# MLP items whole in one slot, rope cosines read from SBUF, and rope outputs turned back in row tiles, in a four-layer transformer

**Profile.** The page is one execution under the profiler, slowest core; times in us unless marked ns, Lnnn a source line. Parts: engine busy times, 40 slices in busy tenths (PEclk is TensorE's granted clock), DMA queues, the critical chain, the costliest instruction groups (busy, mean ns, idle before and its releaser), DMA issues.

```text
span 809.5 us, 24195 instructions
## 1 busy us (share of the span) xinstructions
PE 723.9 (89%) x10088; PEld 595.2 (74%) x10088; DVE 481.2 (59%) x820; ACT 446.9 (55%) x948; POOL 342.5 (42%) x569
## 2 busy tenths in 40 slices
PE   5988878879999999999999999999999878887775
PEld 4766656658887877888888888888888767666554
DVE  4768855537667667666535545555554657886430
ACT  3657766554545355546566446445745546766561
POOL 5253533759788877778411200111020332423211
PEclk9989999989999999999999999999999999999897
DMA  9320000000000020000002000000000000000000
GB/s 331 135 106 2 2 2 2 2 2 2 2 2 3 2 87 21 2 2 2 2 2 106 2 2 2 2 2 2 2 4 1 2 2 2 3 3 2 9 7 13
DMA packets 5675, 17.72 MB, mean 22 GB/s; under 512 B 1472, under 2 KB 3776, under 8 KB 4800
## 3 DMA queue, kind: packets, MB, share of 16 engines
q1 hardware_dynamic: 5568, 16.18, 5.4%
HBM read 15.65 MB, written 0.52 MB: 20 GB/s over the span
## 4 chain that ended last, share of the span: by engine, by line
PE 76%; DVE 10%; ACT 6%; issue 5%; POOL 3%; DMA 0%; ACTq 0%; POOLq 0%; DVEq 0%
PE ps L1145 9%; PE ps L1326 9%; PE ps L1263 8%; PE ps L1264 7%; PE ps L1304 7%; PE ps L1174 6%; DVE top L957 5%; PE ps L1112 5%; PE ps L1199 5%; PE ps L1131 4%; PE ps L1121 4%; PE ps L1212 4%; DVE shifted L970 3%; PE ps L1288 2%; PE ps L1160 2%
## 5 line engine op out<-in xcount | busy, mean ns | idle before, releaser
L739 ACT ACTIVATE probsT<-ps 128x512 f32<-128x512 f32 x216 | 122.0, 596 | 251.2 <-PE ps L1174 247.0
L957 DVE TENSOR_REDUCE top<-ps 128x8 f32<-128x1024 f32 x128 | 156.4, 1222 | 47.9 <-PE ps L1112 36.7
L608 POOL TENSOR_TENSOR var_eps<-mean_var,epsilon 128x2 f32<-128x2 f32 x48 | 9.4, 195 | 346.5 <-DVE mean_var L913 346.5
L970 DVE TENSOR_TENSOR shifted<-ps,top 128x1024 f32<-128x1024 f32 (+1 forms) x128 | 141.2, 1103 | 4.4
L1038 DVE TENSOR_TENSOR xs<-ps,xs 128x256 f32<-128x256 f32 x48 | 20.3, 424 | 146.7 <-PE ps L1326 108.0
L666 POOL TENSOR_TENSOR qk<-unrotated,small_sb 128x512 f32<-128x512 f32 x64 | 80.5, 1277 | 43.7 <-ACT unrotated L835 43.7
L1174 PE MATMUL ps<-small_sb,shifted 64*128 64x64 f32 x2048 | 92.2, 231 | 0.1
L1174 PEld LDWEIGHTS ps<-small_sb,shifted 64*128 64x128 f32 x2048 | 77.8, 143 | 12.5 <-issue 2.0
L1145 PEld LDWEIGHTS ps<-v,probsT 128*64 128x64 f32 x2048 | 65.3, 137 | 28.4 <-issue 19.2
L1263 PE MATMUL ps<-hT,wide_w 128*128 128x256 f32 x256 | 82.2, 403 | 1.1 <-ACT probsT L739 1.0
L1145 PE MATMUL ps<-v,probsT 128*64 128x65 f32 x2048 | 73.8, 224 | 8.9 <-issue 5.9
(11 more groups left out here) (118 smaller groups left out, 1331.2 us busy)
## 6 DMA issues: line engine op xcount, KB each, us to landing
wide_w<-weights_dram SPq DMA_DIRECT2D x4, 2048.0 KB, 8.6
w_sb<-weights_dram SPq DMA_DIRECT2D x3, 512.0 KB, 11.8
wide_w<-mod_w_dram SPq DMA_DIRECT2D x1, 1408.0 KB, 10.8
small_sb<-small_dram SPq DMA_DIRECT2D x1, 1233.5 KB, 7.8
w_sb<-weights_dram SPq DMA_DIRECT2D x4, 256.0 KB, 11.8
w_sb<-weights_dram SPq DMA_DIRECT2D x1, 768.0 KB, 13.9
xs<-x_dram SPq DMA_DIRECT2D x4, 128.0 KB, 3.2
out_dram<-xs SPq DMA_DIRECT2D x4, 128.0 KB, 1.8
```

Source lines behind the costliest of these rows:

```text
L739: nc.scalar.activation(probsT[PROBS_AT[n]][:, :, HALF * half:HALF * half + HALF], ring(("turned", n, half)).rearrange("p (j n) -> p j n", ...
L957: nc.vector.tensor_reduce(top[k % 2][:].rearrange("p (h b) -> p h b", h=banks), score_blocks(n), AX.X, ALU.max, negate=True).then_inc(top_ ...
L970: nc.vector.tensor_tensor(shifted[k % 2][:, 0:some * each, :].rearrange("p (h b) m -> p h b m", b=each), score_blocks(n)[:, 0:some], top[k ...
```

**Starting point.**

| what | before |
|---|---|
| median of 3 runs | 811.32 us |
| profiled execution, its time / its span | 811.59 us / 809.5 us |
| TensorE matmul busy | 723.9 us (89%) |
| VectorE busy | 481.2 us (59%) |
| ScalarE busy | 446.9 us (55%) |
| GpSimd busy | 342.5 us (42%) |
| chain that ended last, by engine | PE 76%, DVE 10%, ACT 6%, issue 5%, POOL 3% |

**Task.**

```python
for layer in layers:
    h = ln(x) * (1 + scale1) + shift1
    x = x + attend(h @ Wq, h @ Wk, h @ Wv) @ Wo + bo          # layer 1: rope(q), rope(k)
    h = ln(x) * (1 + scale2) + shift2
    x = x + attend(h @ Wq2, ctx @ Wk2, ctx @ Wv2) @ Wo2 + bo2  # layer 1: ctx normalized, rope; layer 3: ctx @ W_ctx + b_ctx
    h = ln(x) * (1 + scale3) + shift3
    x = x + gelu(h @ W1 + b1) @ W2 + b2                        # layer 2: (a * gelu(g)) @ W2, a and g halves of h @ W1 + b1
# rope: even' = even * cos - odd * sin ; odd' = even * sin + odd * cos
# attend: softmax(q k^T / sqrt(d)) v, head by head
```

**Modification.**

- An up projection and its gelu are done in one slot everywhere, straight from PSUM. Of the last three MLP items the up projections come at slots 128, 132 and 133 and the down projections at 131, 134 and 134; the last scores are those of slot 127. The last copies of heads and outputs there go from ScalarE to VectorE.
- The product with the cosines reads the copy of q and k in SBUF, not PSUM; the PSUM bank is awaited through that copy.
- The outputs of rope slots are turned back in two halves of 64 rows, right behind the turn of the shifted scores, as those of the other wide layer are.
- A normalization is (x - mean) * rstd in one instruction, without the two small products ahead of it.
- The simulation that assigns the places has three engines' times instead of one, and a whole MLP item (not a half) decides whether ScalarE shifts a quarter of the scores.

```diff
-def up_slot(i, half=0):
-    at = attention_out_slot(i - PAIRS) + (3 if GLU[layer_of(i)] else 2)
-    return at + half if in_halves(i) else at
-
-
-def in_halves(i):
-    at = attention_out_slot(i - PAIRS) + 2
-    return not GLU[layer_of(i)] and at in QUAD and is_narrow(QUAD[at][0])
+
+
+TAIL_UP = {ITEMS - 3: SLOTS, ITEMS - 2: SLOTS + 4, ITEMS - 1: SLOTS + 5}
+TAIL_DOWN = {ITEMS - 3: SLOTS + 3, ITEMS - 2: SLOTS + 6, ITEMS - 1: SLOTS + 6}
+
+
+def up_slot(i):
+    return TAIL_UP.get(i, attention_out_slot(i - PAIRS) + (3 if GLU[layer_of(i)] else 2))
 
 
 def down_slot(i):
-    return up_slot(i, 1) + (2 if in_halves(i) else 1)
+    return TAIL_DOWN.get(i, up_slot(i) + 1)
...
-    return n in NARROW_NO and not any(half == 1 or not in_halves(i) for i, half in ups_at(n - 1))
+    return n in NARROW_NO and not ups_at(n - 1)
 
 
 def back_early(n):
 
-    return n in PLAIN_NO and n + 2 in PLAIN_NO
+    return n in WIDE_NO and n + 2 in WIDE_NO
...
+LAST, LAST_ITEM = max(QUAD), max(NARROW_ITEMS)
...
-                    return by_cos_ready, 2 * ROPE_NO[i] + key[2] + 1
+                    return unrotated_ready, 2 * ROPE_NO[i] + key[2] + 1
...
-                nc.gpsimd.tensor_tensor(minus_rstd[p][:], rstd[p][:], minus_one[:], ALU.mult).then_inc(minus_ready, 1)
-                pool.wait_ge(minus_ready, k + 1)
-                nc.gpsimd.tensor_tensor(offset[p][:], mean_var[p][:, :, 0], minus_rstd[p][:],
-                                        ALU.mult).then_inc(offset_ready, 1)
-                pool.wait_ge(offset_ready, k + 1)
                 if i >= PAIRS:
 
                     pool.wait_ge(normT_ready, NORMT_NO[i - PAIRS] + 1)
                 for b in range(NB):
-                    last = nc.gpsimd.tensor_scalar(normed[p][:, b, :], xs[p][:, b, :], rstd[p][:, b:b + 1],
-                                                   offset[p][:, b:b + 1], ALU.mult, ALU.add)
+                    last = nc.gpsimd.tensor_scalar(normed[p][:, b, :], xs[p][:, b, :], mean_var[p][:, b, 0:1],
+                                                   rstd[p][:, b:b + 1], ALU.subtract, ALU.mult)
                 last.then_inc(normed_ready, 1)
...
-                if n in PLAIN_NO:
-                    for half in range(2):
-                        dst = oT[e % 2][:, 2 * q:2 * q + 2, :].rearrange("p g (b h n) -> p h (g b) n", b=NB, n=HALF)[:, half]
-                        nc.scalar.copy(dst, ring(("back", n, half))[:, 0:W].rearrange("p (j n) -> p j n", n=HALF)
-                                       ).then_inc(oT_ready, 1)
-                else:
-                    nc.scalar.copy(oT[e % 2][:, 2 * q:2 * q + 2, :], ring(("back", n, 0)).rearrange("p (g c) -> p g c", g=2)
+                for half in range(2):
+                    dst = oT[e % 2][:, 2 * q:2 * q + 2, :].rearrange("p g (b h n) -> p h (g b) n", b=NB, n=HALF)[:, half]
+                    nc.scalar.copy(dst, ring(("back", n, half))[:, 0:W].rearrange("p (j n) -> p j n", n=HALF)
                                    ).then_inc(oT_ready, 1)
 
-            def gelu(i, half):
+            def gelu(i):
                 e, layer = MLP_ITEM[i], layer_of(i)
-                for u in range(F // 2):
-                    f = F // 2 * half + u
-
-                    act.wait_ge(up_projected, F * e + (f + 1 if GLU[layer] else F // 2 * (half + 1)))
+                for f in range(F):
+                    u, half = (f, 0) if GLU[layer] else divmod(f, 2)
+
+                    act.wait_ge(up_projected, F * e + (f + 1 if GLU[layer] else 2 * (u + 1)))
                     if f == 0 and e >= 2:
 
                         act.wait_ge(out_projected, OUT_NO[MLP_ITEMS[e - 2]] + 1)
                     at = (layer * 2 + GLU[layer]) * F + f
                     bias = small_part("h_b")[:, at:at + 1]
                     if GLU[layer]:
-                        nc.scalar.activation(gate[e % 2][:, f, :], ring(("up", i, half, u))[:, W:2 * W], GELU[layer],
+                        nc.scalar.activation(gate[e % 2][:, f, :], ring(("up", i, u))[:, W:2 * W], GELU[layer],
                                              bias=bias).then_inc(gate_ready, 1)
                     else:
-                        nc.scalar.activation(hidden[e % 2][:, f, :], ring(("up", i, half, 0))[:, u * W:(u + 1) * W],
-                                             GELU[layer],
-                                             bias=bias).then_inc(hidden_ready, 1)
-
-            def take_up(i, half):
-
-                e, c, layer = MLP_ITEM[i], HALVES_MLP[i], layer_of(i)
-                act.wait_ge(up_projected, F * e + F // 2 * (half + 1))
-                if half == 0 and e >= 2:
-
-                    act.wait_ge(out_projected, OUT_NO[MLP_ITEMS[e - 2]] + 1)
-                for u in range(F // 2):
-                    f = F // 2 * half + u
-                    at = layer * 2 * F + f
-                    nc.scalar.activation(hidden[e % 2][:, f, :], ring(("up", i, half, 0))[:, u * W:(u + 1) * W], ACT.Identity,
-                                         bias=small_part("h_b")[:, at:at + 1]).then_inc(up_copied, 1)
-                if half == 1:
-                    act.wait_ge(up_copied, F * c + F)
-                    nc.scalar.activation(hidden[e % 2][:], hidden[e % 2][:], GELU[layer]).then_inc(hidden_ready, F)
+                        nc.scalar.activation(hidden[e % 2][:, f, :], ring(("up", i, u))[:, half * W:(half + 1) * W],
+                                             GELU[layer], bias=bias).then_inc(hidden_ready, 1)
...
-                    take_back8(i)
+                    if i != LAST_ITEM:
+                        take_back8(i)
                 if n in SHARED_NO:
                     shift_last(n)
                 if n - 1 in QUAD:
                     exponents(n - 1, 1)
                 if back_early(n - 2):
                     take_back(n - 2)
-                if pair_end(n - 2):
+                if pair_end(n - 2) and n - 2 != LAST:
                     copy_heads8(n - 2)
...
+            def copy_last_heads8():
+
+                dve.wait_ge(heads_ready, QUAD_NO[LAST] + 1)
+                dve.wait_ge(o8_turned, PAIR_NO[LAST] - 1)
+                nc.vector.tensor_copy(heads8[PAIR_NO[LAST] % 2][:], ring(("heads8", LAST))[:, 0:W]).then_inc(last_heads8_copied, 1)
+
+            def take_last_back8():
+                e = ATT_ITEM[LAST_ITEM]
+                dve.wait_ge(back8_turned, NARROW_ITEM[LAST_ITEM] + 1)
+                dve.wait_ge(out_projected, OUT_NO[ATT_ITEMS[e - 2]] + 1)
+                nc.vector.tensor_copy(oT[e % 2][:, 0, :], ring(("back8", LAST_ITEM))[:, 0:W]).then_inc(last_oT8_ready, 1)
...
                     nc.vector.tensor_tensor(by_cos[k % 2][:, j, :].rearrange("p (j n) -> p j n", n=P),
-                                            ring(("qk", m, j)).rearrange("p (j n) -> p j n", n=P), cos,
+                                            unrotated[k % 2][:, j, :].rearrange("p (j n) -> p j n", n=P), cos,
                                             ALU.mult).then_inc(by_cos_ready, 1)
...
+                if n - 2 == LAST:
+                    copy_last_heads8()
+                if LAST_ITEM in back8_at(n):
+                    take_last_back8()
...
-            def mlp_up(i, half):
+            def mlp_up(i):
                 s, p = divmod(i, PAIRS)
                 layer = layer_of(i)
-                if half == 0:
-                    pe.wait_ge(weights_loaded[s], 16)
-                    pe.wait_ge(hT_ready, NORMT_NO[i] + 1)
-                for u in range(F // 2):
-                    f = F // 2 * half + u
-
-                    if GLU[layer] or u == 0:
-                        dst = await_place(("up", i, half, u))
+                pe.wait_ge(weights_loaded[s], 16)
+                pe.wait_ge(hT_ready, NORMT_NO[i] + 1)
+                for f in range(F):
+
+                    u, half = (f, 0) if GLU[layer] else divmod(f, 2)
+                    dst = ring(("up", i, u)) if half else await_place(("up", i, u))
                     for j in range(2 if GLU[layer] else 1):
-                        at = j if GLU[layer] else u
+                        at = j if GLU[layer] else half
                         last = mm(dst[:, at * W:(at + 1) * W], weight(s, "w1")[:, (j * F + f) * P:(j * F + f + 1) * P], hT[p][:],
                                   start=True, stop=True)
                     last.then_inc(up_projected, 1)
...
-                halves = 2 if n in PLAIN_NO else 1
-                dst = [await_place(("back", n, half)) for half in range(halves)]
+                dst = [await_place(("back", n, half)) for half in range(2)]
                 pe.wait_ge(o64_ready, k + 1)
-                N = P // halves
                 for g in range(2):
                     for b in range(NB):
-                        for half in range(halves):
-                            rows = slice(N * half, N * half + N)
-                            last = nc.tensor.transpose(dst[half][:, (NB * g + b) * N:(NB * g + b + 1) * N],
```

(99 more changed lines are left out.)

25 lines of the change are left out of this document (5 added, 20 removed).

**Predicted.** TensorE was taken to bound the two middle layers, and waits through ScalarE and TensorE's queue order the narrow layers and tail. Sum: 811 - 8 (tail) - 2 (whole items, normalization) - 4 (rope) = 797 us, between 785 and 811.

**After the run.** The edit saved 2.7% of the run time.

The changed kernel takes 786.38 us (median of 4 runs, 785.71 to 789.49) beside 808.79 us for the kernel before in the same comparison: a ratio of 0.9725, 95% interval 0.9666 to 0.9784. The profiled execution has a span of 784.3 us (809.5 before); TensorE's mean granted clock over it is 0.991 (0.966 before).

A forecast was written before the change was run, and what follows sets the result against it.

The forecast's parts named there:

- The tail: Behind the last scores: moving MLP products behind the last attention item or into its waits saves 8 us.
- Items whole in narrow slots and the shorter normalization: Narrow slots: three other MLP items made whole, plus the shorter normalization, give perhaps 2 us.
- Rope: Rope layer: turning back in row tiles saves 8 us at most; 4 us left, against the cosine product's two SBUF operands.
- the 0.25 us per slot of the row tiles: Rope slots: turning back takes 0.35 us in row tiles instead of 0.60, in 32 slots 8 us at most.
- The rival: Rope slots: cosine and sine products exclude each other, costing 22 us against 14 saved: 819 us; chance one in ten.
- Banks freed by the copy help a little: Rope layer: banks freed by the copy instead of the cosine product help a little; no separate size given.

**Why the prediction was right, and where its sum was wrong.**

The kernel before takes 808.8 us in this comparison and the changed kernel 786.4 us, a ratio of 0.9725. The main cause is in the narrow layers, in three parts of nearly one size, each measured by putting it back alone: MLP items whole in one slot (796.2 us with three of them in halves again, 9.8 us), the outputs of narrow items turned back ahead of the application of probabilities (795.9 us with the old order, 9.5 us), and the last MLP items behind the last scores (795.1 us with the old places, 8.7 us). No run with one of these put back was below 793.4 us and none of the changed kernel above 789.5, so each part is clear of noise, though not which is the largest. Together they are 28.0 us; the rope layer took back about 7 us. This is no exact division of the 22.4 us, since the parts depend on each other.

Much of the gain goes along with TensorE's clock, which the prediction leaves out. By the mean granted clock (0.966 of 809.5 us, 0.991 of 784.3 us) TensorE ran at 1.2 GHz for about 55 us before and 14 us after, all of it before row maximum 34 or behind row maximum 96; it was busy for 49.7 and 13.6 us of this time. A down projection of 16 matmuls took 2.02 us at 2.4 GHz and 3.75 us at 1.2 GHz in the kernel before:

```profile
803.06 3.75 PE L1212 MATMUL ps<-w_sb,hidden 128*128 128x128 f32 x16 [1.02 <-ACT hidden L784]
```

So the 36.1 us less are worth at most 36.1 x (1 - 2.02 / 3.75) = 16.7 us, an estimate that takes all of them to lie on the chain. In the one wait that was followed up the clock fell while TensorE was already idle; how the rest of the gain divides into waits and clock was not measured.

The prediction, 797 us with a range of 785 to 811, had the direction and the range, but three of its terms were wrong, with errors of either sign: two gains missed, and a loss taken for a gain. That the time lies within the range, 1.4 us above its lower end, is in part luck: the loss made up for some of the missed gains.

- **The tail: 8 us predicted, 6.4 to 8.7 us measured.** The mechanism was read rightly from the page before: a gelu's table loads in front of exponents, and 6.8 us of MLP products in front of the last attention item.
- **Items whole in narrow slots and the shorter normalization: 2 us predicted, 9.8 us measured for the first.** This step failed. It priced what ScalarE saves within a slot and not the chain that starts at the down projection. Halves moved that projection from one slot behind the up projection to three; the residual and the next normalization came later, and on GpSimd the normalization fell behind 5 us of rope products and sums, so that with the halves put back TensorE stood idle 6.70 us in one place (3.73 us before the change; in the changed kernel it does not wait for it there). TensorE's granted clock around it (row maxima 24 to 34) was 0.89 before, 0.90 with the halves put back and is 0.97 now.
- **The normalization did not get shorter.** Its two small products, 0.19 us each, are gone, but the remaining operation takes 795 ns instead of 448, twice per item: 0.69 us more against some 0.55 us less with their gaps. It was not put back by itself.
- **The order of the narrow outputs: not in the sum at all, 9.5 us measured.** On TensorE it is a mere rearrangement. But the output projection waits for ScalarE's copy of that output: with the later turn the copy came later, TensorE waited 0.55 us for it, and with that one slot of nearly every narrow item was 0.6 us longer (3.91 us against 3.32). Ten such slots give 5.9 us; for the rest, mostly a stretch of lower clock in the first narrow layer, the order is not shown to be the cause.
- **Rope: 4 us of gain predicted, 6.8 us of loss measured between row maxima 38 and 62 (190.0 us against 183.2).** The step that failed was to count the 0.25 us per slot of the row tiles as time saved on the chain. The turn back did shrink, from 0.60 to 0.44 us, but right behind the turn of the scores TensorE then waited for VectorE's division (3.4 us between 235 and 400 us) and, ahead of the next projections and turns of a normalization, for the exponents (6.4 us). Between row maxima 38 and 62 its idle time rose from 5.5 to 12.7 us, and its busy time stayed (177.7 and 177.3 us). With the turn back put late again that stretch takes 183.7 us and the kernel 780.1 us. The stretch is then no better than before the change. Why is open: the halves take two banks where one was enough, and GpSimd's products are slower, but no run took one bank with row tiles.
- **The rival, that cosine and sine products exclude each other: its mechanism is real, its price was not 22 us.** Both products grew (686 to 1158 ns, 1277 to 1647 ns) once VectorE read two operands from SBUF, and shrank to 692 and 1279 ns when the cosines came from PSUM again. The Trainium skill, SBUF — State Buffer, section "Who interferes with whom", states that a VectorE instruction with two SBUF inputs contends with a GpSimd instruction that reads SBUF; the trace agrees, with these four numbers. Within the changed kernel the 55 sine products that overlap a cosine product took 1708 ns on average, the nine others 1274. The step that failed in the rival was to put that growth on the chain in 32 slots. It fell into slack of VectorE and GpSimd except at the entry to the rope layer, some 4 to 6 us, a lower clock included (63.2 against 59.0 us, 64.9 against 59.0); with the cosines put back alone the kernel took 783.1 us, 3.3 us less, which is not clear of noise.
- **"Banks freed by the copy help a little": 13.3 us, if the turn back is late** (183.7 us of rope stretch against 197.0 with cosines from PSUM), and minus 1.0 us if it is early. The prediction added what depends on each other: whether a bank is free early counts only where TensorE's next instruction needs that bank.

**What to carry to other kernels.**

Follow a late result past its own slot: what ended late here was a residual two slots on, and a normalization behind it in a third engine's queue; that was worth 9.8 us where the sum had 2. When an instruction moves on one engine, look up what takes its result in the next engine's fixed queue, and who waits for that. Compare the granted clock of stretches with the same work, since part of what a wait costs can show there. And where buffers rotate, time an operand's source and an instruction's place as a square of four runs: the two runs alone (783.1 and 780.1 us against 786.4) pointed to some 777 us for the pair, which took 789.4.

**What the runs showed of the hardware that was not expected.**

- A GpSimd tensor_scalar of 128x128 took 448 ns as (x * rstd + offset) and 795 ns as (x - mean) * rstd, with the mean taken from a small tile that holds mean and variance side by side; 128x96 took 422 and 688 ns. Which of the two differences costs it was not tried.
- When the two products compete, both lose: on average the cosine product rose by 472 ns and the sine product by 370 ns, while GpSimd's sums from two other tiles stayed at 1288 ns (1269 before).
